# Sums over field triples in a DLRM tower: 33 summed columns over sets of 126 and 127 pair rows in place of 44 columns over sets of 112 and 106

## The diff under test

The 26 fields are split into 14 and 12 as before, but each part is split again into groups (cliques) and single fields. Set 0 has 126 pair rows and is multiplied by 16 columns, set 1 has 127 rows and is multiplied by 19; one of the columns of each is the constant one; the sets share the 57 rows from 69 to 125. `make_triples` multiplies only the columns of its set, 64 and 76 in place of 108. A PSUM bank takes 8 slots of set 0 or 4 of set 1, and `copy_triples` reads it in the order in which `triples` is stored. The pairs are made by fewer and longer multiplications, the folding is written anew, and all of it stands ahead of the pairs of the first tile on VectorE. The last four gathers of a tile are fields 14 to 17. The zeroing of `diag` moves to ScalarE, and the loop over tiles is unrolled. Lines left out are those of the setup and of the rest of the folding.

```diff
+N_A, N_B = 14, 12
+C1, C2, A_SINGLE = range(0, 6), range(6, 11), range(11, 14)
+B_SINGLE, K1, K2 = range(0, 4), range(4, 8), range(8, 12)
+CLIQUE = 4
+ONE = N_A
+THIRD = FIELDS + 1
+FIRST_OF = [A_SINGLE[0], 0]
+STOP_OF = [THIRD, ONE + 1 + len(B_SINGLE)]
+THIRDS = [STOP_OF[t] - FIRST_OF[t] for t in range(2)]
+ONE_AT = [ONE - FIRST_OF[t] for t in range(2)]
...
+X1 = 0
+X2 = by_distance(X1 + len(A_SINGLE) * (len(C1) + len(C2)), len(A_SINGLE))
+X3 = X2[-1]
+IN_C1 = by_distance(X3 + len(C1) * len(C2), len(C1))
+IN_C2 = by_distance(IN_C1[-1], len(C2))
+CONST = IN_C2[-1]
+IN_K = by_distance(CONST + 1, CLIQUE)
+K_ROWS = IN_K[-1] - IN_K[0]
+Y3 = IN_K[0] + 2 * K_ROWS
+Y1 = [Y3 + len(K1) * len(K2)]
+Y2 = [Y1[0] + 16, Y1[0] + 20]
+ONE_B = Y2[1] + 3
+Y2 += [ONE_B + N_B, ONE_B + N_B + 2]
+Y1 += [Y2[3] + 1]
+ROWS = Y1[1] + 16
+FROM = [0, IN_C1[0]]
+STOP = [Y3, ROWS]
+SET = [STOP[t] - FROM[t] for t in range(2)]
...
+RUN = [8, 4]
+RUNS = [SLOTS // RUN[t] for t in range(2)]
+ALL_RUNS = sum(RUNS)
...
-PER_BANK = 4
-RUNS = SLOTS // PER_BANK
...
-BASE = 5
-LOW, HIGH = 0, 1
-FROM = [BASE, 0]
...
-MIDDLE = 3
-MID_STOP = SPLIT + MIDDLE
-MIDDLE_ROWS = 1 + MIDDLE * (MIDDLE + 1) // 2
-N_ABOVE = FIELDS - MID_STOP
-ROWS = [SUMMED[LOW] + MIDDLE_ROWS, SUMMED[HIGH] + BASE_ROWS]
-THIRDS = [range(BASE, FIELDS), [l for l in range(FIELDS) if not SPLIT <= l < MID_STOP]]
-START = [0, ROWS[LOW], ROWS[LOW] + ROWS[HIGH]]
...
+FOLD_ORDER = list(A_SINGLE) + list(C1) + list(C2) + [N_A + b for b in range(N_B)]
+W2_PIECES = [(0, 7), (7, 14), (14, 26)]
...
+FOLD_GROUPS = [(0, 0, 3, 1), (0, 4, 8, 2), (1, 0, 4, 3), (1, 4, 8, 3), (1, 8, 12, 3), (1, 12, 14, 3), (1, 15, 19, 3),
+               (0, 8, 12, 4), (0, 12, 16, 4)]
...
+            def multiply(rows, first, n, other, m):
+                let_pool_read()
+                dst = pairs[:, :, rows:rows + n * m].rearrange("p s (i j) -> p s i j", j=m)
+                a = emb_t[:, :, first:first + n].unsqueeze(3).broadcast_to([P, SLOTS, n, m])
+                b = emb_t[:, :, other:other + m].unsqueeze(2).broadcast_to([P, SLOTS, n, m])
+                return nc.vector.tensor_tensor(dst, a, b, ALU.mult)
...
+            def multiply_clique(at, first, n):
+                for d in range(n):
                     let_pool_read()
-                    at, i = pairs_with(j)
-                    n_i = min(j, FIELDS - 1) + 1 - i
-                    last = nc.vector.tensor_tensor(
-                        pairs[:, :, at:at + n_i], emb_t[:, :, i:i + n_i],
-                        emb_t[:, :, j:j + 1].broadcast_to([P, SLOTS, n_i]), ALU.mult)
+                    last = nc.vector.tensor_tensor(pairs[:, :, at[d]:at[d] + n - d], emb_t[:, :, first:first + n - d],
+                                                   emb_t[:, :, first + d:first + n], ALU.mult)
+            def multiply_tile(n):
+                b_at = ONE + 1
+                n_c = len(C1) + len(C2)
                 if n:
-                    dve.wait_ge(pairs_ready, 2 * n)
+                    dve.wait_ge(pairs_second, n)
                 if n == 1:
                     dve.wait_ge(diag_shared, 1)
-                place_fields(n, 0, and_diag=False)
+                transpose_fields(n, 0)
                 if n:
-                    dve.wait_ge(tri_ready, RUNS * (2 * n - 1))
-                multiply_pairs(range(0, SPLIT)).then_inc(pairs_ready, 1)
+                    dve.wait_ge(tri_ready, ALL_RUNS * (n - 1) + RUNS[0])
+                for i in range(n_s):
+                    multiply(X1 + i * n_c, A_SINGLE[0] + i, 1, 0, n_c)
+                for x in range(0, len(C1), 3):
+                    multiply(X3 + x * len(C2), C1[0] + x, 3, C2[0], len(C2))
+                multiply_clique(X2, A_SINGLE[0], n_s)
                 if n:
-                    dve.wait_ge(tri_ready, RUNS * 2 * n)
-                if n:
-                    spread_diag(nc.vector.tensor_copy, range(GROUPS), 0, SPLIT)
-            def multiply_high(n):
-                if n:
-                    place_fields(n, 1)
-                    multiply_middle()
-                for part in range(2, LAST):
-                    place_fields(n, part)
-                place_fields(n, LAST).then_inc(diag_ready, 1)
-                multiply_base()
-                multiply_pairs([ONE] + list(range(SPLIT, FIELDS))).then_inc(pairs_ready, 1)
...
+                    dve.wait_ge(tri_ready, ALL_RUNS * n)
+                    spread_diag(nc.vector.tensor_copy, range(GROUPS), *PARTS[0])
+                multiply_clique(IN_C1, C1[0], len(C1))
+                multiply_clique(IN_C2, C2[0], len(C2))
+                transpose_fields(n, 1)
+                spread_diag(nc.vector.tensor_copy, range(GROUPS if n else BY_DVE), *PARTS[1])
+                multiply_clique(in_k1, b_at + K1[0], CLIQUE)
+                multiply_clique(in_k2, b_at + K2[0], CLIQUE).then_inc(pairs_first, 1)
+                for part in range(2, len(PARTS)):
+                    transpose_fields(n, part)
+                    last = spread_diag(nc.vector.tensor_copy, range(GROUPS if n else BY_DVE), *PARTS[part])
+                last.then_inc(diag_ready, 1)
+                multiply(Y3, b_at + K1[0], CLIQUE, b_at + K2[0], CLIQUE)
+                multiply(Y1[0], b_at, 2, b_at + K1[0], 2 * CLIQUE)
+                multiply(Y1[1], b_at + 2, 2, b_at + K1[0], 2 * CLIQUE)
+                multiply_clique(Y2, b_at, CLIQUE)
+                nc.vector.tensor_copy(pairs[:, :, ONE_B:ONE_B + N_B], emb_t[:, :, b_at:b_at + N_B]).then_inc(pairs_second, 1)
+            for n in range(TILES):
+                multiply_tile(n)
...
+            def x1(fields):
+                rows = f1[:, :, X1:X2[0]].rearrange("h s (i a) -> h s i a", i=n_s)[:, :, :, fields]
+                add(rows[:, of_b], from_a(slice(A_SINGLE[0], N_A), of_b, fields).rearrange("h i s a -> h s i a"),
+                    from_a(fields, of_b, slice(A_SINGLE[0], N_A)).rearrange("h a s i -> h s i a"))
+                return add(rows[:, singles], rows[:, singles],
+                           from_a(fields, singles, slice(A_SINGLE[0], N_A)).rearrange("h a s i -> h s i a"))
...
+                if l in A_SINGLE:
+                    over, rows = w1x[:, AB_AT:A_COLS], slice(0, ROWS)
+                    over_at = AB_AT
+                elif l < N_A:
+                    over, rows = w1x[:], slice(BASE, ROWS)
+                    over_at = 0
+                else:
+                    b = l - N_A
+                    over, rows = (w1y[:, 0:N_A * N_B], slice(SET[0], ROWS)) if b in B_SINGLE else (w1y[:], None)
+                    over_at = 0
+                    if b >= len(tower_ps):
+                        pe.wait_ge(fold_by_dve, b - len(tower_ps) + 1)
+                    nc.tensor.matmul(tower_ps[b % len(tower_ps)][:, 0:SET[0]], w_l, w1s[:, 0:SET[0]], start=True, stop=True)
+                last = nc.tensor.matmul(bank[:, over_at:over_at + over.shape[1]], w_l, over, start=True, stop=True)
...
+            pe.wait_ge(fold_by_dve, N_B)
+            for at, (t, first, stop, sums) in enumerate(FOLD_GROUPS[:W1_GROUP]):
+                pe.wait_ge(folded, sums)
+                transpose_cols(at, t, first, stop)
...
-            dve.wait_ge(fold_used, N_HIGH + EARLY)
-            cross_as_higher(low_order[:EARLY]).then_inc(added, 1)
-            multiply_low(0)
-            dve.wait_ge(fold_used, N_HIGH + MOST)
...
+            def make_triples(n, t):
+                pe.wait_ge([pairs_first, pairs_second][t], n + 1)
+                pe.wait_ge(diag_ready, n + 1)
+                if n == 0:
+                    pe.wait_ge(diag_shared, 1)
+                    pe.wait_ge(cleared, 3)
+                    pe.wait_ge(fold_by_act, FIELDS)
+                    pe.wait_ge(fold_by_dve, N_B)
+                width = GROUPS * THIRDS[t]
+                for r in range(RUNS[t]):
+                    run = n * ALL_RUNS + t * RUNS[0] + r
+                    if run >= BANKS:
+                        pe.wait_ge(tri_used, run - BANKS + 1)
+                    for q in range(RUN[t]):
+                        s = r * RUN[t] + q
+                        dst = tri_ps[0:SET[t], run % BANKS, q * width:(q + 1) * width]
+                        last = nc.tensor.matmul(dst.rearrange("p (g l) -> p g l", g=GROUPS),
+                                                pairs[:, s, FROM[t]:STOP[t]], diag[:, s, :, FIRST_OF[t]:STOP_OF[t]],
+                                                start=True, stop=True)
                     last.then_inc(tri_ready, 1)
             def make_z(n):
-                for t in (LOW, HIGH):
-                    pe.wait_ge(tri_used, n * (2 * RUNS) + RUNS * (t + 1))
-                    for l in THIRDS[t]:
-                        last = nc.tensor.matmul(z_ps[:, 0:P], fold[0:ROWS[t], t, l, :], triples[0:ROWS[t], t, l, :],
-                                                start=(t == LOW and l == FROM[t]), stop=(t == HIGH and l == FIELDS - 1))
-                        if t == HIGH and l == FIELDS - 1:
```

(261 more changed lines are left out.)

427 lines of the change are left out of this document (210 added, 217 removed).

## The program it belongs to

```python
def _cin_layer(x_prev, x0, W, b):
    return jnp.einsum('bik,bjk,hij->bhk', x_prev, x0, W) + b[None, :, None]
e = jnp.stack([tbl_0[ids[:, 0]], ..., tbl_25[ids[:, 25]]], axis=1)   # 512 x 26 x 32
x1 = _cin_layer(e, e, W1, b1)          # W1 128 x 26 x 26
x2 = _cin_layer(x1, e, W2, b2)         # W2 128 x 128 x 26
z = jnp.sum(jnp.concatenate([x1, x2], axis=1), axis=-1)
h = jnp.concatenate([z, dense_ctx], axis=1)
h = jnp.maximum(h @ W_top1 + b_top1, 0.0)
h = jnp.maximum(h @ W_top2 + b_top2, 0.0)
y = h @ W_top3
```

## Baseline

| | before |
|---|---|
| median of 3 runs | 175.6 us |
| profiled execution's own time | 175.14 us |
| its span | 173.3 us |
| PE busy | 153.1 us (88%) |
| DVE busy | 96.0 us (55%) |
| ACT busy | 94.3 us (54%) |
| POOL busy | 103.5 us (60%) |
| chain that ended last | POOL 57%, issue 18%, PE 18% |

### Its profile

One profiled execution on the slowest core, in us unless ns is written; L12 is line 12 of the kernel. 1 busy time (PEld: TensorE's weight loads), 2 busy tenths in 40 slices (PEclk: granted clock), 3 DMA queues, 4 the chain that ended last, 5 costly groups with the idle time before them and its releaser, 6 DMA issues.

```text
span 173.3 us, 3713 instructions
## 1 busy us (share of the span) xinstructions
PE 153.1 (88%) x1290; PEld 148.4 (86%) x1290; DVE 96.0 (55%) x581; ACT 94.3 (54%) x224; POOL 103.5 (60%) x111
## 2 busy tenths in 40 slices
PE   6999993409999999889999987999998389999984
PEld 6999993409999999879999986999998289999983
DVE  1873899599996965791049279600692793000010
ACT  2089989315796901259990124999113238992021
POOL 5777777777777777777777777777777400000000
PEclk9999999655799999999999999999999978999999
DMA  5971100000100000110000000000000000000000
GB/s 118 392 260 17 17 11 11 17 13 11 19 12 12 20 11 11 15 15 15 15 14 14 11 12 15 11 15 12 13 10 15 11 2 0 0 2 0 4 0 0
DMA packets 5344, 5.10 MB, mean 29 GB/s; under 512 B 2353, under 2 KB 4529, under 8 KB 5330
## 3 DMA queue, kind: packets, MB, share of 16 engines
q0 software_dynamic: 3360, 1.72, 6.4%
q1 hardware_dynamic: 1906, 3.15, 5.2%
q10 hardware_dynamic: 64, 0.07, 0.2%
HBM read 4.93 MB, written 0.00 MB: 28 GB/s over the span
## 4 chain that ended last, share of the span: by engine, by line
POOL 57%; issue 18%; PE 18%; DMA 3%; DVE 1%; POOLq 1%; ACT 1%
POOL emb L270 57%; PE tri_ps L588 8%; PE z_ps L600 6%; DMA emb<-in_tbl,idx 1%; DMA idx<-in_ids 1%; PE h_ps L629 1%; DVE diag L237 1%; PE tri_ps L629 1%; POOLq L110 1%; PE h_ps L645 1%; PE tri_ps L645 1%; PE h_ps L610 1%; DVE emb_t L363 0%; PE y_ps L655 0%; PE h_ps L605 0%
## 5 line engine op out<-in xcount | busy, mean ns | idle before, releaser
L270 POOL DMA_INDIRECT emb<-in_tbl,idx x104 | 102.1, 981 | 32.3 <-issue 31.4
L588 PEld LDWEIGHTS tri_ps<-diag,pairs 128*112 128x112 f32 (+1 forms) x512 | 52.8, 185 | 3.7 <-issue 3.7
L588 PE MATMUL tri_ps<-diag,pairs 128*112 128x108 f32 (+1 forms) x512 | 53.4, 269 | 2.9 <-DVE diag L237 2.9
L732 ACT COPY triples<-tri_ps 112x352 f32<-112x352 f32 (+1 forms) x64 | 49.6, 850 | 9.9 <-PE tri_ps L588 9.7
L600 PE MATMUL z_ps<-triples,fold 106*128 106x128 f32 (+1 forms) x352 | 40.0, 275 | 0.0
L600 PEld LDWEIGHTS z_ps<-triples,fold 106*128 106x128 f32 (+1 forms) x352 | 39.6, 192 | 0.0
L336 DVE TENSOR_TENSOR pairs<-emb_t 128x384 f32<-128x384 f32 (+13 forms) x108 | 35.8, 398 | 0.2
L363 DVE STREAM_TRANSPOSE emb_t<-emb 128x448 f32<-128x448 f32 (+3 forms) x16 | 9.4, 589 | 37.3 <-DMA emb<-in_tbl,idx 37.2
L237 DVE COPY diag<-emb_t 32x256 f32<-32x256 f32 (+3 forms) x57 | 16.4, 288 | 1.0
L748 ACT ACTIVATE z_sb<-z_ps,b2x 128x128 f32<-128x128 f32 x4 | 1.5, 368 | 26.3 <-PE z_ps L600 26.3
L496 DVE TENSOR_SCALAR h_sb<-tri_ps,vec_sb 128x128 f32<-128x128 f32 x2 | 0.6, 347 | 23.3 <-PE tri_ps L629 23.3
(11 more groups left out here) (85 smaller groups left out, 135.3 us busy)
## 6 DMA issues: line engine op xcount, KB each, us to landing
emb<-in_tbl,idx POOLq DMA_INDIRECT x104, 2.4
wt_sb<-in_W_top SPq DMA_DIRECT2D x2, 512.0 KB, 7.9
w_sb<-in_L_rec_W SPq DMA_DIRECT2D x1, 768.0 KB, 5.3
w_sb<-in_L_rec_W SPq DMA_DIRECT2D x1, 576.0 KB, 6.7
w_sb<-in_L_rec_W SPq DMA_DIRECT2D x1, 338.0 KB, 3.9
w_sb<-in_L_rec_W SPq DMA_DIRECT2D x1, 320.0 KB, 7.0
idx<-in_ids SPq DMA_DIRECT2D x1, 52.0 KB, 2.3
dense_sb<-in_dense_ctx ACTq DMA_DIRECT2D x1, 32.0 KB, 2.1
```

The costliest lines, as they stand in the source:

```text
L270: nc.gpsimd.indirect_dma_start(out=emb[:, t, col:col + EMB], out_offset=None, in_=tables[f], in_offset=bass.IndirectOffsetOnAxis(ap=idx[:, ...
L588: last = nc.tensor.matmul(tri_ps[0:ROWS[t], run % BANKS, q * width:(q + 1) * width], pairs[:, s, START[t]:START[t + 1]], diag[:, s, :, :]. ...
L732: nc.scalar.copy(dst[:, r * PER_BANK:(r + 1) * PER_BANK, :, :], tri_ps[0:ROWS[t], run % BANKS, 0:PER_BANK * GROUPS * THIRD].rearrange("p ( ...
```

## A guess before measuring

The prediction took GpSimd's gathers, then a serial tail of triples, z and dense layers, to bound the kernel. Saving 2.4 us in z and 3.5 in triples, less 0.4 taken back, turned 175.6 into 170.1 us, range 166.5 to 175.

## Measured

The edit cost 7.3% of the run time.

The changed kernel takes 187.9 us (185.9 to 188.5, four runs) against 175.6 us: ratio 1.0725, 95% interval 1.0584 to 1.0866. It is slower, and far outside the predicted range. Of the profiled executions, the span went from 173.3 to 185.1 us. Of the later run with identity matmuls, two of ten executions took 186.4 and 186.7 us at a mean clock of 0.889 (0.94 to 0.97 in the other eight), about the time and the clock of the changed kernel (0.872 to 0.897): they are left out of its ratio, and as no trace of them is kept, what happened in them is not shown.

A forecast was written before the change was run, and what follows sets the result against it.

The forecast's parts named there:

- TensorE then needs about 28 us a tile, 84 us for three tiles; if the first triples start by 55 us, that is hidden: Tiles 0 to 2 on TensorE: 34 less 6 us each, done before the last tile's triples can start at 139.5 us.
- I estimate 80 ns, or 10.2 us: Last tile's 128 triples instructions on TensorE: 80 ns each with 64 and 76 moving columns, against 96 ns at 108.
- z, 2.4 us less: Last tile's z matmuls: 44 columns fall to 33, so 9.84 us becomes 7.4 us.
- The dense layers and z's remainder, unchanged: Serial tail after the last tile's z: about 10 us, with no saving counted there.
- A start of the last tile set by the gathers: Last tile's triples: the unchanged chain of 104 gathers on GpSimd lets them start no earlier than 139.5 us.
- 0.4 us for gathers held up by VectorE: Gathers: longer VectorE instructions hold them up, so 0.4 us of the 5.9 us saving is taken back.
- The prediction's way to a slower kernel: Head: late folding starts first triples only at 68 us, TensorE sets the end, 182 us; chance of slower 0.09.
- The stage takes about 10.6 us: Last tile's triples with ScalarE's copies, 9.8 us, just keeping up: 3.5 us less than before.
- 5.9 us off the last tile, from its triples to the end: Last tile: sum of 2.4 us saved in z and 3.5 us in the triples stage.

## Looking back

### Why the prediction failed

**The main cause of the measured outcome is TensorE's clock in the first tile.** TensorE stood idle for 1.84 us ahead of the first triples; about 1 us into them the clock fell to 0.50, and it did not rise while they ran, with 64 and 76 moving columns under 126 and 127 stationary ones. They took 26.7 us; the same instructions take 14.3 in every later tile: 12.4 us more. With the gap filled by ten matmuls of the identity and nothing else changed, they took 14.1 us and the kernel 174.4 us (median of ten) in place of 187.9, no different from the kernel before within 2%. So 13.5 us, more than the whole loss of 12.3, went with the filling. With all 108 columns in the second set instead, and the gap left, the clock rose about 10 us earlier and the kernel took 181.7 us. The trace shows the clock rise under load, just after 48 us on the transposes and at about 78.8 us on the z matmuls, but it also shows 26 us of unbroken busy time in which it did not.

**The step that failed: "TensorE then needs about 28 us a tile, 84 us for three tiles; if the first triples start by 55 us, that is hidden".** The condition held: they started at 50.6 us. The three tiles took 103.0 us, 43.1 for the first and 29.9 for each of the next two, so TensorE and not the gathers set the end, and the last tile's triples started at 153.6 us in place of 139.5. Two terms of the step were wrong, and the first is the larger: it priced the first tile like any other, at a clock of 1.00 (13.2 us too little beside 29.9, nearly all of it the clock's), and it had the triples get 3.5 us cheaper where they got 1.8 us dearer. That the other tiles came out only 1.9 us above 28 is luck: the 28 was 34 less 6, from a window of 34 us that held more than one tile, and a tile took 30.7 us before (75.4 to 106.2 us). The trace before had the sign: after the wait of 2.76 us for the last gather the clock was at 0.50 from 141 to 143 us, and the last tile's triples took 14.13 us against 12.5 in the middle tiles.

**"I estimate 80 ns, or 10.2 us" for a tile's triples: wrong.** The prediction let a triples instruction get cheaper with its moving columns, 108 to 64 and 76. It measured 112 ns, and the stage 14.29 us, against 12.5 in the middle tiles before. The cost of these instructions follows the larger of stationary and moving columns: with 127 stationary, 76 and 108 moving columns both gave 7.3 us for 64 instructions; with 64 moving columns, 126 stationary ones gave 7.3 us and 64 gave 3.9. Before, 106 and 112 stationary columns beside 108 moving ones were nearly balanced, at 98 ns an instruction; the change cut the side that then no longer counted, and lengthened the other. The trace before hinted at it: a z instruction of 128 stationary columns takes 112 ns, and the last layer's, with a single stationary column beside 128 moving, still come about 110 ns apart (0.60 us for the four less 0.27 for the last, over three), so the cost isn't a sum:

```profile
136.14 0.60 PE L655 MATMUL y_ps<-h_sb,vec_sb 128*1 128x128 f32 x4 [0.72 <-ACT h_sb L763]
```

**z, 2.4 us less: right.** 33 columns took 7.41 us where 44 took 9.84. **The dense layers and z's remainder, unchanged: right**, 9.8 us in the last tile before and after. **A start of the last tile set by the gathers: wrong, as above.** **0.4 us for gathers held up by VectorE: no run shows the term.** The last gather was issued by 138.1 us against 136.8, 1.3 us later and off the path; by what is not shown.

**The late head is the second cause.** The first triples started 8.8 us later than before, behind the folding that now stands ahead of the pairs. At 29.9 us a tile the last tile's triples could start at 140.3 us at best, about when the last gather allows; with the slow first tile they started at 153.6. By my estimate from these numbers a head as early as before, with the slow first tile kept, would have started them at 144.8 us and given a kernel of about 179 us; no run shows it. The prediction's way to a slower kernel named TensorE as what would set the end, and it did, but by a start at 68 us, which didn't happen.

**"The stage takes about 10.6 us", held by ScalarE's copies: wrong.** The copies were priced at 1.07 us for 512 elements and took 0.585. The new order writes long runs in `triples`, which may be why; no run separates it. The copies never bounded the stage: ScalarE waited for TensorE ahead of each of the 48, 48.3 us in all.

**5.9 us off the last tile, from its triples to the end: 2.3 us came.** That stretch took 31.5 us against 33.8: z gave 2.4 and the triples, at a clock of 1.00, took 14.29 us against 14.13. With the gap ahead of the first tile filled, the last triples start 1.5 us later than before (141.0 against 139.5), which leaves 0.8 us in all. With 62 of set 0's rows left out, where the gathers set the end again, TensorE waited 4 to 6 us for the last one, the clock was at 0.50 when the last triples began, and the kernel took 172.3 us, still not the forecast 170.1.

The account of the 11.8 us of span: first triples 8.8 us later; first tile 43.1 us against 33.6, +9.5; the next two together 59.8 against 61.3, -1.5; no wait for the last gather, -2.8; last tile to the end 31.5 against 33.8, -2.3. Sum +11.7.

### What to carry to other kernels

Where every matmul brings its own stationary operand, as the triples here do, price it by the larger of its stationary and its moving columns (76 and 108 beside 127 both cost 112 ns, 64 beside 64 cost 58), and see which side is larger before cutting one. Where a stage follows an idle gap of TensorE, read the granted clock across the gap and in the stage: instructions with few moving columns beside their stationary ones kept a stage at 0.50 for 26 us here, and ten matmuls in the gap were worth 13.5 us. A saving of work beneath another engine's chain counts only from where the two cross.

### What the runs showed of the hardware that was not expected

- The clock can stay at 0.50 while TensorE is busy without a pause: 26 us at 0.50 with 126 and 127 stationary and 64 and 76 moving columns, after an idle gap of 1.84 us. Instructions of the same shapes kept 1.00 for 14 us in every later tile, where the longest idle gap just before was 0.7 us, and in the first one with the gap filled. With 108 moving columns in the second half the clock rose some 5 us into them, and with 64 stationary and 64 moving columns about 4 us after their start.
- Adding 32 unused columns to half of the triples instructions made the kernel 6.2 us faster, and adding twenty instructions made it 13.5 us faster.
- ScalarE copied 512 elements from PSUM in 585 ns when it read with a stride and wrote runs of 32, and 352 in 778 ns when it read in order and wrote with a stride.
